# The reciprocal roots of a Mamba stage's norms: from ScalarE and VectorE to powers on GpSimd

## The chip, the cores and the metric

The kernel runs on one core of a Trainium2 chip. The core has five engines, each with an instruction queue of its own: TensorE (PE in the profile, PEld for its weight loads), VectorE (DVE), ScalarE (ACT), GpSimd (POOL) and SyncE (SP), which only issues transfers here. The engines meet at semaphores: an instruction raises one when it is done, and an engine stands still at a wait until the count is there. The metric is the time of one execution in microseconds on the device, as the median of several runs.

## The reference

The program computes two layers on x of 4 sequences with 512 tokens of 512 features: a Mamba-2 block, a mixture of 32 experts, an attention and a low-rank mixture, each behind a layer norm and with a residual. The change lies in the Mamba block and in the layer norm ahead of it. Cut to what matters:

```python
def _layernorm(x, axis=-1, eps=1e-05):
    m = jnp.mean(x, axis=axis, keepdims=True)
    v = jnp.var(x, axis=axis, keepdims=True)
    return (x - m) / jnp.sqrt(v + eps)

# Mamba block, on u = _layernorm(x)
zxbcdt = u @ W_in.T                      # z, xBC, dt
xBC = silu(conv over 4 tokens(xBC) + conv_b);  x, B, C = split(xBC)
dt = softplus(dt + dt_bias)
y = _chunked_scan(x, dt, -exp(A_log), B, C, D)
y = y * silu(z)
yg = y.reshape(b, l, NGROUPS, NORM_GS)   # 8 groups of 128
rstd = rsqrt(mean(yg * yg, axis=-1) + 1e-5)
y = (yg * rstd).reshape(b, l, D_INNER) * norm_weight
x = x + y @ W_out.T
```

## The kernel before, in words

The stages follow one another: `mamba` (the first 755 us of the profile), `router`, `experts`, `attention`, `low_rank`. Each engine has its program written out by hand, and semaphores alone set the order between engines; there is no planner.

The Mamba stage goes through the sequences b = 0 to 3. For each it transposes the normalised rows (L485), projects the step sizes (L496), projects and convolves the 12 channel tiles (TensorE L509, ScalarE L283, L286 and L290, VectorE L381), and then goes through four chunks c = 0 to 3 of 128 tokens. In a chunk, TensorE's queue holds in this order: the gate's projection (L541), the decay scores (L550, read from V), sums (L555), the products of B and C (L559), the transposes of the *previous* chunk's normalised output (L466), the state's part of the output (L570), the previous chunk's output product (L473), the diagonal part (L579) and the new state (L585).

- ScalarE applies silu to the gate (L305), takes the root for the previous chunk's group norm (`group_root`, L257; at c = 2 also `root`, L253, for the next sequence's layer norm), then the exponentials of the decays (L314, L320), and copies the transposed output (`turned`, L263). For the last chunk of a sequence the root stands after the next sequence's four copies of the transposed input (L269). Silu, Sqrt and Exp each have a table that is loaded ahead of them (ACT_TABLE_LOAD).
- VectorE's queue for a chunk: layer-norm statistics of the next sequence (c = 0 and 1: two tiles each with L337 and L338; at the end of c = 1 L340) or its normalised rows (c = 2 and 3: two L346 each, at c = 2 behind the reciprocal L345); masked products Gm (L398, two halves, which L570 waits for, since it writes the banks that they read); decays times Gm (L402); xdec (L407); the residual (L351); the output sum T (L413, L417); the state S (L422, L424); and, after GpSimd's part of T, the group norm: squares (L432), sums (L434), mean plus epsilon (L436, raises `gn_var`), a wait for the root (`gn_sd`), the reciprocal (L438) and the normalised output (L441, raises `yn_ready` for L466). So the group norm of chunk c runs while TensorE is at the start of chunk c + 1, and the layer-norm work and Gm of chunk c + 1 stand right behind it in VectorE's queue. b = 3 has no layer-norm work.
- GpSimd's queue for a chunk: xdt and xD (L233, two products each), V of the next chunk (L221), then T + xD (L243) and, as the chunk's last product, T times the gate (L246). Right behind L246 stand xdt and xD of the next chunk.

Of the kernel before, what the change touches and what calls it, by code (L numbers as in the profile page):

```python
# [17 lines left out]
ALU = mybir.AluOpType  # L18
# [3 lines left out]
P = 128  # L22
# [63 lines left out]
def mamba(nc, io, xs, cst, tbl, zi, dr):  # L86
# [3 lines left out]
    with ExitStack() as ctx:  # L90
# [38 lines left out]
        T = sb("T", [P, HEADS, HD])  # L129
        sq = sb("sq", [P, D_INNER])  # L130
        gn = sb("gn", [P, 4, GROUPS])
        yT = sb("yT", [P, KI, P])
        ps = ctx.enter_context(nc.psum_tensor("a_ps", [P, 8, 512], F32))

        cst_ld, tbl_ld, small_ld, cleared = sem("cst_ld"), sem("tbl_ld"), sem("small_ld"), sem("cleared")
        x0_ld, x_ld, dt_ld, z_ld = sem("x0_ld"), sem("x_ld"), sem("dt_ld"), sem("z_ld")
        xbc_ld = [sem(f"xbc_ld{i}") for i in range(MT // W_TILES)]
        prep, tap_ready = sem("prep"), sem("tap_ready")
        neg_a = sem("neg_a")
        w_out_ready = sem("w_out_ready")  # L140
        step = sem("step")
# [37 lines left out]
        def is_at(b, place):  # L179
            return isinstance(b, int) and b == place  # L180
# [28 lines left out]

        @block.gpsimd  # L210
        def _(eng):
            eng.wait_ge(small_ld, 7 * 16)
            eng.wait_ge(cst_ld, 16)
            with eng.Fori(0, SEQS) as b:
                def decay_rows(c):

                    if c == 0:
                        eng.wait_ge(dA_ready, b + 1)

                    eng.wait_ge(seg_ps, b * (4 * TPS) + 4 * c)  # L220
                    eng.tensor_tensor(V[:, :, :], spread(dA[:, c, :].unsqueeze(2), [P, HEADS, P]),  # L221
                                      spread(after.unsqueeze(1), [P, HEADS, P]), ALU.mult).then_inc(v_ready, 1)

                decay_rows(0)
                for c in range(TPS):
                    eng.wait_ge(xb_ready, b * TPS + c + 1)

                    eng.wait_ge(yd_ps, b * TPS + c)
                    for out, by, ready in ((xdt, dt[:, c, :], xdt_ready), (xD, hv[:, 2, :], xd_ready)):
                        for g in range(XG):  # L230
                            heads = HEADS // XG
                            src = xB[:, c, g * P:(g + 1) * P].rearrange("p (j d) -> p j d", d=HD)
                            eng.tensor_tensor(  # L233
                                out[:, g * heads:(g + 1) * heads, :].rearrange("p (r j) d -> p r j d", j=2),
                                spread(src.unsqueeze(1), [P, heads // 2, 2, HD]),
                                spread(by[:, g * heads:(g + 1) * heads].rearrange("p (r j) -> p r j", j=2)
                                       .unsqueeze(3), [P, heads // 2, 2, HD]), ALU.mult).then_inc(ready, 1)
                    if c + 1 < TPS:
                        decay_rows(c + 1)

                    eng.wait_ge(t_ready, b * TPS + c + 1)
                    eng.wait_ge(xd_ready, b * (2 * TPS) + 2 * c + 2)
                    eng.tensor_tensor(T[:, :, :], T[:, :, :], xD[:, :, :], ALU.add).then_inc(pstep, 1)  # L243
                    eng.wait_ge(pstep, b * TPS + c + 1)
                    eng.wait_ge(z_ready, b * (2 * TPS) + 2 * c + 2)
                    eng.tensor_tensor(T[:, :, :], T[:, :, :], zs[:, c % 2, :].rearrange("p (h d) -> p h d", d=HD),  # L246
                                      ALU.mult).then_inc(y_ready, 1)

        @block.scalar
        def _(eng):  # L250
            def root(b):
                eng.wait_ge(ln_var, b + 1)
                eng.activation(sd[:, 1, :], sd[:, 0, :], ACT.Sqrt).then_inc(ln_sd, 1)  # L253

            def group_root(b, c):
                eng.wait_ge(gn_var, b * TPS + c + 1)
                eng.activation(gn[:, 2, :], gn[:, 1, :], ACT.Sqrt).then_inc(gn_sd, 1)  # L257

            def turned(b, c):

                for j in range(2):
                    eng.wait_ge(yT_ps, b * (2 * TPS) + 2 * c + j + 1)
                    eng.activation(yT[:, 4 * j:4 * j + 4, :], ps[:, 4 + j, :].rearrange("p (k n) -> p k n", k=4),  # L263
                                   ACT.Copy).then_inc(yT_ready, 1)

            def sequence(b):
                for t in range(TPS):
                    eng.wait_ge(xT_ps, b * TPS + t + 1)
                    eng.activation(xnT[:, :, chunk(t)], ps[:, 6 + t % 2, :].rearrange("p (k n) -> p k n", k=KD),  # L269
                                   ACT.Copy).then_inc(xT_ready, 1)  # L270
                if not is_at(b, 0):
                    group_root(b - 1, TPS - 1)
                if is_at(b, 0):
                    eng.wait_ge(small_ld, 7 * 16)
                    eng.activation(hv[:, 1, :], hv[:, 1, :], ACT.Exp).then_inc(neg_a, 1)
                eng.wait_ge(dt_abs, b + 1)
                eng.activation(sp[:, 2, :], sp[:, 1, :], ACT.Exp, scale=-1.0).then_inc(dt_exp, 1)
                for m in range(MT + 1):
                    if m < MT:
                        eng.wait_ge(xbc_ps, b * MT + m + 1)  # L280

                        eng.wait_ge(conv_done, b * MT + max(m - 1, 0))
                        eng.activation(raw[:, m % 2, TAPS - 1:], ps[:, 2 + m % 4, :], ACT.Copy).then_inc(raw_ready, 1)  # L283

                        eng.wait_ge(raw_ready, b * MT + m + 1)
                        eng.activation(acc[:, m % 2, :], raw[:, m % 2, 0:SEQ], ACT.Identity, bias=cb[:, m:m + 1],  # L286
                                       scale=cw[:, m, 0:1]).then_inc(tap_ready, 1)
                    if m >= 1:
                        eng.wait_ge(conv_done, b * MT + m)
                        eng.activation(xc[:, m - 1, :], acc[:, (m - 1) % 2, :], ACT.Silu).then_inc(xc_ready, 1)  # L290
                if is_at(b, 0):
                    for k in range(KI):
                        eng.activation(w_out[:, k, :], w_out[:, k, :], ACT.Copy, scale=nw[:, k:k + 1])\
                           .then_inc(w_out_ready, 1)
                else:
                    turned(b - 1, TPS - 1)
                for c in range(TPS):
                    eng.wait_ge(xb_ps, b * TPS + c + 1)
                    eng.activation(xB[:, c, :], ps[:, 6 + c % 2, :], ACT.Copy).then_inc(xb_ready, 1)
                for c in range(TPS):  # L300

                    eng.wait_ge(y_ready, b * TPS + max(c - 1, 0))
                    for j in range(2):
                        eng.wait_ge(z_ps, b * (2 * TPS) + 2 * c + j + 1)
                        eng.activation(zs[:, c % 2, 512 * j:512 * j + 512], ps[:, j, :], ACT.Silu).then_inc(z_ready, 1)  # L305
                    if c >= 1:
                        group_root(b, c - 1)
                    if c == NORM_AT and not is_at(b, SEQS - 1):
                        root(b + 1)

                    eng.wait_ge(yd_ps, b * TPS + c)
                    for j in range(4):
                        eng.wait_ge(seg_ps, b * (4 * TPS) + 4 * c + j + 1)
                        eng.activation(E[:, 4 * j:4 * j + 4, :], ps[:, 2 + j, :].rearrange("p (h l) -> p h l", h=4),  # L314
                                       ACT.Exp).then_inc(e_ready, 1)
                    eng.wait_ge(sums_ps, b * TPS + c + 1)

                    eng.wait_ge(yo_used, b * TPS + c)
                    eng.wait_ge(s_ready, b * TPS + c)
                    eng.activation(ex[:, :, :], ps[:, 1, 0:3 * HEADS].rearrange("p (a h) -> p a h", a=3),  # L320
                                   ACT.Exp).then_inc(ex_ready, 1)
                    if c >= 1:
                        turned(b, c - 1)

            root(0)
            sequences(eng, sequence)
            group_root(SEQS - 1, TPS - 1)
            turned(SEQS - 1, TPS - 1)

        @block.vector  # L330
        def _(eng):
# [10 lines left out]
            def normal(b, t, chain):  # L342
                if t == 0:
                    eng.wait_ge(ln_sd, b + 1)
                    chain.done(eng.reciprocal(sd[:, 2, :], sd[:, 1, :]))  # L345
                eng.tensor_scalar(xn[:, t, :], xs[:, b * TPS + t, :], mv[:, t, 0:1], sd[:, 2, t:t + 1],  # L346
                                  ALU.subtract, ALU.mult).then_inc(xn_ready, 1)

# [4 lines left out]
            def sequence(b):  # L353
# [35 lines left out]
                for c in range(TPS):  # L389
# [45 lines left out]
                                                 AX_X, ALU.add))  # L435
                    eng.tensor_scalar(gn[:, 1, :], gn[:, 0, :], 1.0 / P, SSM_EPS, ALU.mult, ALU.add).then_inc(gn_var, 1)  # L436
                    eng.wait_ge(gn_sd, b * TPS + c + 1)
                    chain.done(eng.reciprocal(gn[:, 3, :], gn[:, 2, :]))  # L438

                    eng.wait_ge(yT_ps, b * (2 * TPS) + 2 * c)  # L440
                    eng.tensor_tensor(sq[:, :].rearrange("p (g d) -> p g d", g=GROUPS), Tg,  # L441
# [2002 lines left out]
```

## Time and profile before

Median of three runs: 2884.4 us (2881.6 to 2886.1).

| | |
|---|---|
| profiled execution, its own time | 2886.61 us |
| its span | 2884.5 us |
| busy, TensorE / VectorE / ScalarE / GpSimd | 2686.9 / 1577.7 / 1191.6 / 790.8 us |
| share of the span | 93% / 55% / 41% / 27% |
| mean granted clock of TensorE | 0.961 |
| of it, 0 to 755 us (Mamba): busy in the same order | 674.3 / 439.2 / 260.3 / 226.7 us |

Busy times add up the instructions of an engine; idle time of an engine matters only where another waits for it. In the rows below, a line such as L398 is a line of the kernel; `a<-b,c` is what is written and what is read; `x2` is two instructions of one kind merged into one row, with the time from the start of the first to the end of the second; the bracket at the end is the idle time of that engine just before, and what ended it. A duration runs from an instruction's start to its end, and holds whatever it stood inside.

### The profile page before, as it was taken

How to read it: one execution, taken by the hardware profiler on the slowest of the kernel's cores; microseconds unless marked ns; L12 is line 12 of the kernel's file. 1: busy time of each engine (PE TensorE's matmuls, PEld its weight loads, DVE VectorE, ACT ScalarE, POOL GpSimd, SP SyncE). 2: the span in 40 equal slices, each digit the busy share in tenths (PEclk: the TensorE clock that was granted, in tenths of full speed). 3: DMA queues.
4: the chain of work that ended last, by engine and by line, in shares of the span. 5: the costliest groups of instructions: out<-in, count | busy, mean ns of one | idle time of the engine just before them, and what ended most of it. 6: DMA issues, size and time to landing. Idle time of an engine off the chain costs nothing. (4 is left out here: it accounts for less than half of the span.)

```text
span 2884.5 us, 39331 instructions
## 1 busy us (share of the span) xinstructions
PE 2686.9 (93%) x13858; PEld 2121.5 (74%) x13858; DVE 1577.7 (55%) x2917; ACT 1191.6 (41%) x2348; POOL 790.8 (27%) x837
## 2 busy tenths in 40 slices
PE   7899999999599969999999999699999999999799
PEld 4565656656477759999999999577777787787577
DVE  5565755646544334444444555256666656666564
ACT  4333342333222224444444555255555555555331
POOL 0431414324034434444444544211111111111000
PEclk9999999999699979999999999899999999999989
DMA  5000000000200047777777887632232322221011
GB/s 214 1 1 1 1 0 0 0 0 1 76 30 30 30 160 180 210 197 180 212 190 200 236 234 212 212 123 97 103 103 89 103 89 103 90 100 59 5 40 44
DMA packets 139181, 285.11 MB, mean 99 GB/s; under 512 B 29580, under 2 KB 46732, under 8 KB 138988
## 3 DMA queue, kind: packets, MB, share of 16 engines
q1 hardware_dynamic: 108300, 219.17, 22.1%
q0 software_dynamic: 28608, 59.89, 10.3%
q10 hardware_dynamic: 2128, 4.19, 0.4%
q8 instruction: 81, 1.33, 0.2%
q14 instruction: 64, 0.52, 0.1%
HBM read 219.68 MB, written 66.88 MB: 99 GB/s over the span
## 5 line engine op out<-in xcount | busy, mean ns | idle before, releaser
L1361 PE MATMUL e_ps<-e_w_hi,e_x_hi 128*128 128x352 f32 x912 | 314.4, 345 | 0.0
L1362 PE MATMUL e_ps<-e_w_lo,e_x_hi 128*128 128x352 f32 x912 | 296.7, 325 | 0.0
L1363 PE MATMUL e_ps<-e_w_hi,e_x_lo 128*128 128x352 f32 x912 | 295.4, 324 | 0.0
L1668 ACT ACTIVATE t_pr<-t_ps,t_nb,t_rs 128x128 f32<-128x128 f32 (+3 forms) x256 | 156.8, 616 | 260.8 <-DVE t_nb L1785 260.7
L1188 POOL DMA_INDIRECT x_rows<-e_yo,e_idxa x114 | 182.7, 1603 | 32.2 <-POOL e_idxa L1187 32.2
L1919 PE MATMUL t_ps<-t_w_hi,t_x_hi 128*128 128x512 f32 (+1 forms) x512 | 181.9, 355 | 6.8 <-ACT t_qr L1633 5.4
L1979 PE MATMUL t_ps<-t_kT,t_qT 128*128 128x512 f32 (+3 forms) x512 | 177.3, 445 | 3.3 <-issue 3.3
L1240 ACT ACTIVATE e_x_hi<-e_ps 128x512 fp32r<-128x512 f32 x114 | 68.1, 598 | 267.9 <-PE e_ps L1355 267.9
L509 PE MATMUL a_ps<-a_xnT,a_w_in 128*128 128x512 f32 x384 | 174.6, 618 | 0.0
L1361 PEld LDWEIGHTS e_ps<-e_w_hi,e_x_hi 128*128 128x128 f32 x912 | 173.3, 190 | 0.0
L1921 PE MATMUL t_ps<-t_w_hi,t_x_lo 128*128 128x512 f32 (+1 forms) x512 | 173.2, 338 | 0.0
L1920 PE MATMUL t_ps<-t_w_lo,t_x_hi 128*128 128x512 f32 (+1 forms) x512 | 173.2, 338 | 0.0
L1362 PEld LDWEIGHTS e_ps<-e_w_lo,e_x_hi 128*128 128x128 f32 x912 | 172.9, 190 | 0.0
L1363 PEld LDWEIGHTS e_ps<-e_w_hi,e_x_lo 128*128 128x128 f32 x912 | 172.0, 189 | 0.0
L1307 DVE TENSOR_TENSOR e_h_lo<-e_ps,e_h_hi 128x384 fp32r<-128x384 f32 x114 | 63.6, 558 | 166.3 <-ACT e_h_hi L1255 166.3
L509 PEld LDWEIGHTS a_ps<-a_xnT,a_w_in 128*128 128x128 f32 x384 | 76.1, 199 | 95.4 <-issue 95.2
L1302 DVE TENSOR_TENSOR e_x_lo<-e_ps,e_x_hi 128x512 fp32r<-128x512 f32 x114 | 78.8, 691 | 122.8 <-ACT e_x_hi L1240 122.8
L1205 POOL DMA_INDIRECT e_xg<-xn_rows,e_idxp x114 | 131.8, 1156 | 35.4 <-issue 25.7
L1805 DVE TENSOR_TENSOR t_pT_lo<-t_ps,t_pT_hi 128x512 fp32r<-128x512 f32 (+1 forms) x176 | 112.3, 638 | 52.4 <-ACT t_pT_hi L1678 52.0
L381 DVE SCALAR_TENSOR_TENSOR a_acc<-a_raw,a_cw,a_acc 128x512 f32<-128x512 f32 x144 | 120.2, 841 | 36.5 <-ACT a_acc L286 33.1
L1582 POOL TENSOR_TENSOR t_ssq<-t_ssq,t_eps 128x4 f32<-128x4 f32 x64 | 12.7, 199 | 459.6 <-DVE t_ssq L1772 459.6
L1361 PE MATMUL e_ps<-e_w_hi,e_h_hi 128*128 128x512 f32 x342 | 134.7, 394 | 1.4 <-DVE e_h_lo L1307 1.4
(330 smaller groups left out, 6874.8 us busy)
## 6 DMA issues: line engine op xcount, KB each, us to landing
t_w_hi<-att_hi SPq DMA_DIRECT2D x32, 1024.0 KB, 5.2
t_w_lo<-att_lo SPq DMA_DIRECT2D x32, 1024.0 KB, 7.5
e_raw_g<-in_w_gate SPq DMA_DIRECT2D x32, 704.0 KB, 4.1
e_raw_u<-in_w_up SPq DMA_DIRECT2D x32, 704.0 KB, 4.1
e_raw_d<-in_w_down SPq DMA_DIRECT2D x32, 512.0 KB, 4.0
e_a_raw<-in_w_att SPq DMA_DIRECT2D x16, 640.0 KB, 10.5
att_hi<-e_a_hi SPq DMA_DIRECT2D x16, 640.0 KB, 6.4
att_lo<-e_a_lo SPq DMA_DIRECT2D x16, 640.0 KB, 8.5
```

The costliest lines, as they stand in the source:

```text
L381: ins = eng.scalar_tensor_tensor(acc[:, m % 2, :], raw[:, m % 2, k:k + SEQ], cw[:, m, k:k + 1], acc[:, m % 2, :], ALU.mult, ALU.add)
L509: mm = eng.matmul(ps[:, 2 + m % 4, :], w_in[:, k, c0:c0 + P], xnT[:, k, :], start=(k == 0), stop=(k == KD - 1))
L1188: eng.indirect_dma_start(dr["x"], bass.IndirectOffsetOnAxis(ap=idxa[:, q, c:c + 1], axis=0), yo[:, q, c, :], None, compute_op=ALU.add).the ...
L1205: eng.indirect_dma_start(xg[:, q, k, :], None, dr["xn"], bass.IndirectOffsetOnAxis(ap=idxp[:, q, k:k + 1], axis=0))\
L1361: eng.matmul(out, hi, w_hi[w][:, q, k, :], start=(k == 0), stop=False)
L1362: eng.matmul(out, hi, w_lo[w][:, q, k, :], start=False, stop=False)
L1363: mm = eng.matmul(out, lo, w_hi[w][:, q, k, :], start=False, stop=(k == ks - 1))
L1668: ins = eng.activation(pr[:, (g * NU + u) % PRS, k * w:(k + 1) * w], ps[:, (g * NU + u) % 2, k * w:(k + 1) * w], ACT.Exp, bias=nb[:, c:c + 1],
L1919: eng.matmul(out, xh, wh, start=(k == 0), stop=False)
L1920: eng.matmul(out, xh, wl, start=False, stop=False)
L1921: mm = eng.matmul(out, xl, wh, start=False, stop=(k == ks - 1))
L1979: eng.matmul(ps[:, bank, k * w:(k + 1) * w], qT[:, par, h, chunk(i)], kT[:, par, 0:w], start=True, stop=False)
```

## The change

The roots move from ScalarE to GpSimd, and become the power -0.5, so that the reciprocal on VectorE goes as well. A tile `half` filled with -0.5 is made at the start. GpSimd takes the power of the first layer norm (4 columns) before its loads; then, in each chunk right behind L246, it waits for `gn_var` and takes the power of the group norm (8 columns); at c = 1, if there is a next sequence, it also takes the power of its layer norm (4 columns). The loop over sequences on GpSimd is now a loop over three and a written-out last one.

```diff
         @block.gpsimd
         def _(eng):
+            def root(b):
+                eng.wait_ge(ln_var, b + 1)
+                eng.tensor_tensor(sd[:, 2, :], sd[:, 0, :], half[:, 0:TPS], ALU.pow).then_inc(ln_sd, 1)
+
+            eng.memset(half[:, :], -0.5).then_inc(half_ready, 1)
+            eng.wait_ge(half_ready, 1)
+            root(0)
             eng.wait_ge(small_ld, 7 * 16)
             eng.wait_ge(cst_ld, 16)
-            with eng.Fori(0, SEQS) as b:
+            def sequence(b, last):
...
                     eng.tensor_tensor(T[:, :, :], T[:, :, :], zs[:, c % 2, :].rearrange("p (h d) -> p h d", d=HD),
                                       ALU.mult).then_inc(y_ready, 1)
+                    eng.wait_ge(gn_var, b * TPS + c + 1)
+                    eng.tensor_tensor(gn[:, 3, :], gn[:, 1, :], half[:, :], ALU.pow).then_inc(gn_sd, 1)
+                    if c == NORM_AT - 1 and not last:
+                        root(b + 1)
+
+            with eng.Fori(0, SEQS - 1) as b:
+                sequence(b, False)
+            sequence(SEQS - 1, True)
         @block.scalar
         def _(eng):
-            def root(b):
-                eng.wait_ge(ln_var, b + 1)
-                eng.activation(sd[:, 1, :], sd[:, 0, :], ACT.Sqrt).then_inc(ln_sd, 1)
-
-            def group_root(b, c):
-                eng.wait_ge(gn_var, b * TPS + c + 1)
-                eng.activation(gn[:, 2, :], gn[:, 1, :], ACT.Sqrt).then_inc(gn_sd, 1)
...
-                if not is_at(b, 0):
-                    group_root(b - 1, TPS - 1)
...
-                    if c >= 1:
-                        group_root(b, c - 1)
-                    if c == NORM_AT and not is_at(b, SEQS - 1):
-                        root(b + 1)
...
-            root(0)
             sequences(eng, sequence)
-            group_root(SEQS - 1, TPS - 1)
...
         @block.vector
...
                     eng.wait_ge(ln_sd, b + 1)
-                    chain.done(eng.reciprocal(sd[:, 2, :], sd[:, 1, :]))
...
                     eng.wait_ge(gn_sd, b * TPS + c + 1)
-                    chain.done(eng.reciprocal(gn[:, 3, :], gn[:, 2, :]))
```

## Rows read from the trace of the kernel before

Chunk names in the headings follow TensorE: the group norm seen in the stretch of c is that of chunk c - 1, and b counts the sequences.

**Rows 1.** Waits (engine, line, waited for: us in total, times, longest us), 0 to 755 us.

```profile
DVE a_acc L381 <- ACT a_acc L286: 33.1, 33, 1.1
...
PE a_ps L570 <- DVE a_Gm L398: 14.0, 6, 2.7
...
PE a_ps L466 <- ACT a_E L314: 1.8, 10, 0.2
```

**Rows 2.** Groups by line in 0 to 755 us (columns as part 5 of the page).

```profile
L257 ACT ACT_TABLE_LOAD x16 | 20.5, 1283 | 0.3
```

**Rows 3.** Timeline of c = 1, b = 2 (start us, us, engine, what, [idle before <- releaser]).

```profile
466.87 3.02 POOL L233 TENSOR_TENSOR a_xdt<-a_xB,a_dt 128x512 f32<-128x512 f32 x2
...
466.94 2.05 DVE L432 TENSOR_TENSOR a_sq<-a_T 128x1024 f32<-128x1024 f32 x1 [1.00 <-POOL a_T L246]
...
469.86 2.04 POOL L233 TENSOR_TENSOR a_xD<-a_xB,a_hv 128x512 f32<-128x512 f32 x2
...
470.28 0.64 DVE L436 TENSOR_SCALAR a_gn<-a_gn 128x8 f32<-128x8 f32 x1
...
471.44 1.54 DVE L441 TENSOR_TENSOR a_sq<-a_T,a_gn 128x1024 f32<-128x1024 f32 x1
...
472.06 4.38 POOL L221 TENSOR_TENSOR a_V<-a_dA,cst 128x2048 f32<-128x2048 f32 x1 [0.17 <-PE a_ps L550]
...
474.90 1.57 DVE L340 TENSOR_SCALAR a_sd<-a_mv 128x4 f32<-128x4 f32 x1
...
476.39 1.27 DVE L398 TENSOR_TENSOR a_Gm<-a_ps,cst 128x512 f32<-128x512 f32 x2
...
477.71 3.68 PE L570 MATMUL a_ps<-a_S,a_xc 128*128 128x128 f32 x16 [2.02 <-DVE a_Gm L398]
...
488.10 3.68 PE L579 MATMUL a_ps<-a_xdt,a_E 128*128 128x64 f32 x32
```

**Rows 4.** Timeline of c = 2, b = 2.

```profile
498.94 2.05 DVE L432 TENSOR_TENSOR a_sq<-a_T 128x1024 f32<-128x1024 f32 x1 [0.99 <-POOL a_T L246]
...
504.07 4.37 POOL L221 TENSOR_TENSOR a_V<-a_dA,cst 128x2048 f32<-128x2048 f32 x1 [0.18 <-PE a_ps L550]
...
505.10 4.08 DVE L346 TENSOR_SCALAR a_xn<-xs,a_mv,a_sd 128x512 f32 x2
...
510.43 2.05 PE L570 MATMUL a_ps<-a_S,a_xc 128*128 128x128 f32 x16 [2.65 <-DVE a_Gm L398]
```

**Rows 5.** Timeline of c = 3, b = 2.

```profile
530.03 2.04 DVE L432 TENSOR_TENSOR a_sq<-a_T 128x1024 f32<-128x1024 f32 x1 [0.99 <-POOL a_T L246]
...
538.62 1.95 PE L570 MATMUL a_ps<-a_S,a_xc 128*128 128x128 f32 x16
```

**Rows 6.** Groups by line and form on GpSimd over the whole run.

```profile
L1583 POOL TENSOR_TENSOR t_rs<-t_ssq,t_half 128x4 f32<-128x4 f32 x64 | 64.5, 1007 | 5.0
...
L1572 POOL TENSOR_TENSOR t_sd<-t_sd,t_half 128x1 f32<-128x1 f32 x4 | 2.2, 560 | 0.3
```

**Rows 7.** Timeline of GpSimd, and of VectorE, in attention.

```profile
2003.34 1.01 POOL L1572 TENSOR_TENSOR t_sd<-t_sd,t_half 128x4 f32<-128x4 f32 x1
...
2003.78 0.42 DVE L1796 TENSOR_SCALAR t_pr<-t_pr,t_rinv 128x384 f32<-128x384 f32 x1
```

**Rows 8.** Timeline of the last chunk, c = 3 of b = 3.

```profile
731.12 1.23 DVE L432 TENSOR_TENSOR a_sq<-a_T 128x1024 f32<-128x1024 f32 x1 [3.88 <-POOL a_T L246]
...
733.63 0.17 DVE L436 TENSOR_SCALAR a_gn<-a_gn 128x8 f32<-128x8 f32 x1
...
734.31 1.23 DVE L441 TENSOR_TENSOR a_sq<-a_T,a_gn 128x1024 f32<-128x1024 f32 x1
```

**Rows 9.** Timeline of the start.

```profile
10.19 0.17 DVE L340 TENSOR_SCALAR a_sd<-a_mv 128x4 f32<-128x4 f32 x1
...
10.84 1.92 DVE L346 TENSOR_SCALAR a_xn<-xs,a_mv,a_sd 128x512 f32<-128x512 f32 x4
```

**Rows 10.** Stretch table (us, busy us by engine (instructions), granted clock, DMA, GB/s).

```profile
477.70:481.20 3.50, 3.48 (x16) 3.49 (x17) 3.43 (x2) 0.00 (x0) 0.00 (x0) 0.51 0.00 0
```

More of the change, by code:

```diff
@@ L131, in mamba @@
         gn = sb("gn", [P, 4, GROUPS])
+        half = sb("half", [P, GROUPS])
         yT = sb("yT", [P, KI, P])
@@ L137, in mamba @@
         xbc_ld = [sem(f"xbc_ld{i}") for i in range(MT // W_TILES)]
-        prep, tap_ready = sem("prep"), sem("tap_ready")
+        prep, tap_ready, half_ready = sem("prep"), sem("tap_ready"), sem("half_ready")
         neg_a = sem("neg_a")
```

## The prediction

> **What bounds the kernel now.** I read the busy table first: TensorE leads with 93% of the span, so an edit on ScalarE, VectorE or GpSimd counts only where TensorE waits for it. The edited code runs in the Mamba stage alone, the first 755 us. Its table of waits says who holds TensorE there [rows 1]: the transposes L466 wait for ScalarE's exponentials (L314) ten times, 1.8 us in all, so ScalarE's detour over the root is nearly free; the state product L570 waits six times, 14.0 us in all, for VectorE's masked Gm (L398). The six are chunks c = 1 and c = 2 of the sequences b = 0, 1, 2, which also prepare the next sequence's layer norm; b = 3 prepares none. Then I read one such chunk in the timeline. Before L398 VectorE squares (L432), sums, scales (L436), waits for the root, normalises (L441) and does layer-norm work [rows 3]; TensorE stands 2.02 us until Gm is there.
>
> The same rows show a second fact. GpSimd's product xdt starts at 466.87 and VectorE's L432 at 466.94; L432 then takes 2.05 us, against 1.23 us where GpSimd is idle [rows 8]. L436 takes 0.64 against 0.17, ending as a product of xD ends; the row scaling L346 (both of its products) takes 4.08 us and ends 0.7 us after GpSimd's 4.37 us V does [rows 4], against 1.92 us for four at the start [rows 9]. So products with two inputs in SBUF, and the row scalings, stand while a GpSimd product runs, and get in before the next one.
>
> **The change part by part.**
>
> *ScalarE.* Sixteen group roots and their table loads go, 1.283 us each [rows 2]. Exp now starts when its scores are there, and L466's wait of about 0.15 us goes. In b = 3 that reaches TensorE's path three times: -0.5 us. In the other chunks L570 still waits for Gm, so it is worth nothing.
>
> *The price of a power.* The trace has powers on GpSimd in attention: 1007 ns for 4 columns, 560 ns for one [rows 6], so 149 ns a further column and 1.60 us for the 8 of a group norm. Bounds: 1.01 us (no dearer than 4) and 2.01 us (twice 4). I take 1.60, on the line through both rows. From L436's end to L441's start there were 0.51 us, root and reciprocal included [rows 8]; both hand-overs lie inside that, and I give them 0.2 us. The new gap is 1.8: +1.3 us.
>
> *What stands beside it.* GpSimd now stays at the root, so the four products of xdt and xD start behind it and no longer beside L432 and L436. From L432's start to L436's end there are then 2.68 us, as in the last chunk [rows 8], instead of 3.98 [rows 3]: -1.3 us. The power therefore ends 4.43 us after L432's start, and L441 starts at 471.4 as before. What was gained ahead of the root pays for it; the products come later instead, beside L441 and the layer norm.
>
> xdt is the next instruction on GpSimd, and I let it win the race against L441 as it won against L432: L441 takes 2.05 us and not 1.54. The pair xdt takes 3.02 us, each xD 1.02 [rows 3].
>
> - c = 1: L441 ends at 473.45; L340 comes 1.92 us after it (as before, the statistics between are unchanged) at 475.4, as GpSimd takes its fourth product, and ends with it at 476.4: before, V held it to 476.47. Change 0; -0.9 if it comes just ahead.
> - c = 2: the layer norm's power, 1.01 us, follows the group norm's. L432 started at 498.94 [rows 4], the first power ends at 503.4, the second at 504.4. L441 runs meanwhile, to 504.65. Then xdt (1.0), a row scaling (0.5, as in rows 9), xdt, a row scaling: L398 starts at 507.6 and, with 1.27 for its two products, ends at 508.9; L570 started at 510.43, after 2.65 us of waiting. Change -1.5; -2.5 if both scalings go in one visit.
> - c = 3: V is not there, and L570 did not wait before the change [rows 5]. Now the power ends at 534.45, L441 at 536.55 behind an xdt, the second xdt at 537.45; a scaling to 537.95, an xD to 538.95, the second scaling to 539.45, L398 to 540.7. L570 started at 538.62: +2.1; +1.05 if both scalings go together.
>
> Sum of a sequence: 0 - 1.5 + 2.1 = +0.6, three times: +1.8 us.
>
> Whether the second power holds VectorE is a question of its own. In attention a row scaling of VectorE (L1796) starts 0.44 us into a power and ends 0.15 us before the power does [rows 7]: a power does not hold it. *The Trainium skill, "SBUF — State Buffer", section "Who interferes with whom", says that GpSimd and VectorE share a port pair as a lock kept for the whole instruction, and that the second one fully blocks. The products agree, the power does not. By the page L441 of c = 2 would stand until 504.4, and the sum would be 3 x 0.75 = 2.2 us higher; I go by the row.*
>
> *Queues behind the wait.* Behind the root on GpSimd stand xdt, xD and the next chunk's V. V starts at 476.4 in c = 1 and, 4.4 us long at most, ends by 481; its reader is the next chunk's decay product, near 500. xdt is read by L407 and L579. VectorE's L402 and L407 may stand behind V until 481, but L579 starts at 488.10 [rows 3], as TensorE has its output product first. So this costs 0, with some us in hand; beyond them it would be one for one.
>
> *Between sequences* VectorE's step-size chain starts 1.3 us later, and the convolution with it; VectorE idles there 33.1 us in 33 waits [rows 1], so the lag is made up in two tiles. Cost 0, at most 3 x 1.3.
>
> *First and last.* At the start nothing covers the root: from L340's end to L346 0.48 us [rows 9], now 1.0 + 0.2: +0.7. At the end the gap is bare too, as GpSimd had nothing to collide with: +1.3.
>
> Sum: 0.7 + 1.3 - 0.5 + 1.8 = +3.3 us on the profiled execution's 2886.6 us (span 2884.5). The median of the runs, 2884.4, lies 2.2 lower; from it 2887.7. With the group norm's power at its bounds, ten places (the end, and c = 1, 2 and 3 of three sequences) move by -0.6 or +0.4 each: the sum is then -2.7 or +7.3.
>
> **The rivals.**
> *Port kept for the pair (0.20).* Both scalings in one visit: a sequence gives 0 - 2.5 + 1.05 = -1.45, the sum 1.5 - 4.35 = -2.8, so 2881.6. For it: nothing waits between the two. Against: the port passed to the other engine at each meeting in rows 3.
> *Pauses that also cost the clock (0.20).* In c = 1 of b = 2 the 2.02 us pause [rows 3] is followed by a stretch at a granted clock of 0.51, the lower level, 1.2 GHz [rows 10], and the state product takes 3.68 us instead of 2.05: 1.63. After the 2.65 us of rows 4 it is not. The change puts a new pause of 2 us into c = 3 of three sequences. If each is followed by that, +4.9: 2892.6. It decides from two of the three on (3.3 + 3.3 is over 5.8). A power of 2.01 us leads to the same side, 2891.7.
> *The table loads count (0.04).* If ScalarE's path were TensorE's, 16 x 1.283 = 20.5 us would go: 2864. Rows 1 speak against it, 1.8 us of waits. *The Trainium skill, "ScalarE: Activation LUTs", section "What ACT_TABLE_LOAD costs", puts a switch of set at about 2.66 us with its drain; by that, on the path, 42.6 us would go: 2842. The trace agrees on the load.*
> *It does not do what it says (0.04):* loads stay where they are, and only the powers are added. As loads are nearly free, 3.3 + 0.5: 2888.2.
>
> **How the numbers follow.** Forecast 2887.7 (0.52). Within 0.2% of the time, 5.8 us (2878.6 to 2890.2), is about what a measurement of this kernel can tell from no change. Faster: the table loads' 0.04 and 0.06 of the pair's 0.20, if the power is also cheap: 0.10. Slower: the clock's 0.20, and 0.02 from the forecast's upper end: 0.22. Same: 0.68. The range runs from 2879.0 (the pair with a cheaper power) to 2893.0 (the clock's case).
>
> **What would show it.** Right: the power on 8 columns near 1.6 us; L432 at 1.23 and L436 at 0.17 in every chunk; L441 near 2.05 in c = 1 and 3; L570 waiting for Gm about as long in c = 1, a micro-second and a half less in c = 2, and about 2 us in c = 3, where it did not wait; L441 of the last chunk 1.3 us later after L436. Wrong: no wait in c = 3, or one beyond 3 us; L314 still behind a wait for VectorE; a power of 8 columns outside 1.0 to 2.0; TensorE waiting for L407 or L402.

## The result and the profile after

The changed kernel takes 2879.41 us, the median of 16 runs (2874.56 to 2887.06). The kernel before, timed beside it, takes 2887.64 us (16 runs, 2881.6 to 2893.62); its first three runs, 2884.4, were on the low side. The ratio is 0.9971, 95% interval 0.9964 to 0.9978: 8.2 us faster, where 3.3 us slower was forecast.

| | before | after |
|---|---|---|
| profiled execution, its own time | 2886.61 us | 2884.22 us |
| its span | 2884.5 us | 2882.4 us |
| busy, TensorE / VectorE / ScalarE / GpSimd | 2686.9 / 1577.7 / 1191.6 / 790.8 | 2682.5 / 1584.6 / 1164.1 / 825.6 |
| mean granted clock of TensorE | 0.961 | 0.962 |
| end of the Mamba stage | 754.84 us | 749.33 us |
| wait of the state product L570 for Gm | 14.0 us in 6 | 13.9 us in 9 |

The one profiled execution of the changed kernel is on the slow side of its runs; up to the end of the Mamba stage, the only stage that was edited, it is 5.5 us ahead.

The lines of the changed kernel: the group norm's power is L259, the layer norm's L216; xdt and xD L243, V L231. VectorE's square is L433 (was L432), scale L437 (L436), row scaling L347 (L346), eps and variance L342 (L340), Gm L399 (L398). L441, L466, L570 and L579 keep their numbers. First, the groups by line on GpSimd and the two waits that the change is about (waits: engine, waiting line <- releaser: us in all, times, longest):

```profile
L259 POOL TENSOR_TENSOR a_gn<-a_gn,a_half 128x8 f32<-128x8 f32 x16 | 26.3, 1643 | 44.8 <-DVE a_gn L437 44.8
L216 POOL TENSOR_TENSOR a_sd<-a_sd,a_half 128x4 f32<-128x4 f32 x4 | 4.0, 1008 | 9.6 <-DVE a_sd L342 9.6
```

```profile
DVE a_sq L441 <- POOL a_gn L259: 28.1, 16, 1.8
...
PE a_ps L570 <- DVE a_Gm L399: 13.9, 9, 2.3
```

The power on 8 columns takes 1643 ns; 1.60 us had been read off [rows 6]. Every group norm stands 1.75 us for it. TensorE waits as long as before, but in nine pauses and not in six. How that came about stands in the timeline of the three chunks of b = 2 that [rows 3 to 5] show of before. c = 1:

```profile
465.58 1.23 DVE L433 TENSOR_TENSOR a_sq<-a_T 128x1024 f32<-128x1024 f32 x1 [0.99 <-POOL a_T L256]
...
468.09 0.17 DVE L437 TENSOR_SCALAR a_gn<-a_gn 128x8 f32<-128x8 f32 x1
468.35 1.65 POOL L259 TENSOR_TENSOR a_gn<-a_gn,a_half 128x8 f32<-128x8 f32 x1 [2.80 <-DVE a_gn L437]
...
469.96 3.02 POOL L243 TENSOR_TENSOR a_xdt<-a_xB,a_dt 128x512 f32<-128x512 f32 x2
470.03 2.06 DVE L441 TENSOR_TENSOR a_sq<-a_T,a_gn 128x1024 f32<-128x1024 f32 x1 [1.76 <-POOL a_gn L259]
...
472.94 2.04 POOL L243 TENSOR_TENSOR a_xD<-a_xB,a_hv 128x512 f32<-128x512 f32 x2
...
474.01 1.00 DVE L342 TENSOR_SCALAR a_sd<-a_mv 128x4 f32<-128x4 f32 x1
...
476.25 2.05 PE L570 MATMUL a_ps<-a_S,a_xc 128*128 128x128 f32 x16 [2.31 <-DVE a_Gm L399]
```

c = 2:

```profile
500.22 1.01 POOL L216 TENSOR_TENSOR a_sd<-a_sd,a_half 128x4 f32<-128x4 f32 x1
500.29 1.23 DVE L441 TENSOR_TENSOR a_sq<-a_T,a_gn 128x1024 f32<-128x1024 f32 x1 [1.75 <-POOL a_gn L259]
501.20 2.40 POOL L243 TENSOR_TENSOR a_xdt<-a_xB,a_dt 128x512 f32<-128x512 f32 x2
501.43 2.45 DVE L347 TENSOR_SCALAR a_xn<-xs,a_mv,a_sd 128x512 f32 x2
...
503.80 1.27 DVE L399 TENSOR_TENSOR a_Gm<-a_ps,cst 128x512 f32<-128x512 f32 x2
...
505.13 2.05 PE L570 MATMUL a_ps<-a_S,a_xc 128*128 128x128 f32 x16 [0.90 <-DVE a_Gm L399]
```

c = 3, with the two row scalings L347 and the two products xD each in a row of its own, as an `x2` row hides what ran between its two instructions:

```profile
531.16 1.26 DVE L347 TENSOR_SCALAR a_xn<-xs,a_mv,a_sd 128x512 f32 x1
532.10 1.22 POOL L243 TENSOR_TENSOR a_xD<-a_xB,a_hv 128x512 f32<-128x512 f32 x1
532.34 1.26 DVE L347 TENSOR_SCALAR a_xn<-xs,a_mv,a_sd 128x512 f32 x1
533.28 1.22 POOL L243 TENSOR_TENSOR a_xD<-a_xB,a_hv 128x512 f32<-128x512 f32 x1
533.52 1.27 DVE L399 TENSOR_TENSOR a_Gm<-a_ps,cst 128x512 f32<-128x512 f32 x2
...
534.86 2.05 PE L570 MATMUL a_ps<-a_S,a_xc 128*128 128x128 f32 x16 [1.74 <-DVE a_Gm L399]
```

The reader is to see four things. The square takes 1.23 us, and no longer 2.05, as GpSimd stands at the power. xdt starts 0.07 us ahead of L441 and makes it take 2.06 us. In c = 2 the layer norm's power runs beside L441, which takes its bare 1.23 us: a power does not hold VectorE. And in c = 3 scalings and products take turns: each scaling takes 1.26 us, where four took 1.92 in [rows 9], because it stands until the product ahead of it is through, and each product takes 1.22 us, where an xD took 1.02 in [rows 3]. The start and the last chunk have nothing that hides a power (timeline of the changed kernel, against [rows 9] and [rows 8]):

```profile
10.09 0.17 DVE L342 TENSOR_SCALAR a_sd<-a_mv 128x4 f32<-128x4 f32 x1
10.41 1.01 POOL L216 TENSOR_TENSOR a_sd<-a_sd,a_half 128x4 f32<-128x4 f32 x1 [9.56 <-DVE a_sd L342]
11.45 1.91 DVE L347 TENSOR_SCALAR a_xn<-xs,a_mv,a_sd 128x512 f32<-128x512 f32 x4 [1.19 <-POOL a_sd L216]
```

```profile
728.11 0.17 DVE L437 TENSOR_SCALAR a_gn<-a_gn 128x8 f32<-128x8 f32 x1
728.36 1.64 POOL L259 TENSOR_TENSOR a_gn<-a_gn,a_half 128x8 f32<-128x8 f32 x1 [2.80 <-DVE a_gn L437]
730.03 1.23 DVE L441 TENSOR_TENSOR a_sq<-a_T,a_gn 128x1024 f32<-128x1024 f32 x1 [1.75 <-POOL a_gn L259]
```

Last the stretches, from one chunk's first matmul (L541) to the next one's: c = 1, 2, 3 of b = 2 and the end of the stage from the last L541 on. Columns: window, length, busy us (instructions) of TensorE, its weight loads, VectorE, ScalarE, GpSimd, then the granted clock. The kernel before:

```profile
461.38:493.39 32.01, 29.83 (x147) 20.80 (x146) 20.88 (x19) 8.51 (x13) 14.94 (x8) 0.95 0.00 0
493.39:524.48 31.09, 28.20 (x148) 19.16 (x146) 21.81 (x17) 8.60 (x14) 14.91 (x8) 1.00 0.00 0
524.48:550.79 26.31, 26.16 (x143) 18.31 (x142) 17.43 (x15) 7.22 (x12) 10.43 (x6) 1.00 0.00 0
698.37:754.84 56.47, 38.28 (x167) 23.95 (x165) 23.47 (x21) 11.19 (x17) 15.10 (x8) 0.81 0.00 1
```

The changed kernel:

```profile
460.02:490.30 30.28, 27.97 (x147) 19.13 (x146) 21.43 (x18) 7.21 (x11) 15.78 (x9) 1.00 0.00 0
490.30:519.18 28.88, 27.98 (x147) 19.13 (x146) 22.07 (x15) 7.21 (x11) 18.35 (x10) 1.00 0.00 0
519.18:547.13 27.95, 26.21 (x143) 18.31 (x142) 17.81 (x14) 5.92 (x10) 12.45 (x7) 1.00 0.00 1
693.12:749.33 56.21, 37.30 (x167) 23.65 (x165) 23.06 (x19) 8.21 (x13) 18.32 (x10) 0.84 0.00 0
```

The chunk c = 1 of before has 1.6 us of half clock in it [rows 10]; without it, in b = 1, it takes 30.38. So, with the clock left aside, the path gives: c = 1 -1.06 in b = 0 (30.39 to 29.33) and -0.10 in b = 1 and 2; c = 2 three times -2.22 (31.10 to 28.88); c = 3 three times +1.64 (26.31 to 27.95); b = 3 -0.6 in all (28.09 to 27.89 in c = 1 and 2, and the same -0.20 from L541 to L579 in the last chunk); start +0.64 (L541 of the first chunk at 79.95 for 79.31); end +1.16 (from L579's start to L466's 15.60 for 14.44). Together -1.8 us. Of the other 3.7 of the stage's 5.5, 1.6 are clock in the chunk above. At the end the last output product L473 takes 9.06 us for 9.99, at a granted clock of 0.78 for 0.71, which is 0.9, and the next stage starts 0.3 sooner behind it. The stretches from the L541 of c = 3 to that of the next sequence take 94.36, 95.90 and 95.75 us before and 97.64, 96.19 and 96.19 now; without the +1.64 of c = 3 that is 1.6 more behind b = 0 and 1.4 and 1.2 less behind b = 1 and 2, 0.9 less in all. These differences stand in all three traces of either kernel (e5, e11, e4 and e12 below), but for the start, of which more below, and the half-clock chunk, which e5 has twice.

The same split can be made for whole runs: span times mean granted clock is the time at full clock, the rest is lost to the lower level. It is worked out, and takes it that half clock costs in proportion, as where L570 takes 3.68 us for 2.05; a run's clock has three digits, some 3 us, so only means over many runs are used, here with their standard errors. It also counts lower clock as lost where TensorE stands idle. Where an experiment is set against before below, it is against the runs of before on the same chip (2769.5 and 115.9 us for e1 to e4, 2772.0 and 115.4 for e5 to e8, 2771.7 and 115.4 for e9 to e12).

| kernel | runs | time at full clock | lost to half clock |
|---|---|---|---|
| before | 87 | 2771.3 ± 0.3 | 115.5 ± 0.4 |
| changed | 32 | 2770.3 ± 0.5 | 108.0 ± 0.6 |
| e3, e10 (before, six pauses filled) | 23 | 2770.4 ± 0.6 | 111.4 ± 0.8 |
| e6 (changed, pauses filled) | 11 | 2771.9 ± 0.7 | 110.3 ± 0.9 |
| e7 (before, six pauses longer) | 8 | 2777.1 ± 1.0 | 119.1 ± 1.4 |
| e1 (before, GpSimd held to the root) | 6 | 2764.6 ± 1.2 | 105.2 ± 0.7 |
| e2 (before, GpSimd held to the end of the norm) | 6 | 2755.5 ± 0.9 | 107.4 ± 1.5 |
| e8 (changed, held likewise) | 5 | 2762.9 ± 1.5 | 103.8 ± 1.4 |
| e9 (e2, one pause a sequence filled) | 5 | 2761.8 ± 1.2 | 97.2 ± 1.8 |

The change moves the time at full clock by 1.0 us and the loss by 7.5. Even the 1.0 is no path. In some executions the small matmuls at the start (L496) take 6.98 us though no lower clock is on record there, in others 4.86 with a stretch of half clock on record. The first L541 of the changed kernel then starts at 79.95 us with a mean clock of 0.95 (its first trace), or at 77.83 with 0.91 (e4): some 5 us more in the one column, 3 less in the other. The runs fall into two heaps the same way, under and above 2770 us at full clock, and the six traces of the two kernels lie in the heap that their start says. The kernel before has 32 and 55 runs in them, the changed one 17 and 15. Heap by heap the time at full clock is the same, 2767.7 and 2767.8 us, 2773.4 and 2773.2, and the loss falls from 117.7 to 109.7 and from 114.2 to 106.2, by 8.0 in both. Nearly all of the gain is clock; why the -1.8 us of the rows do not show in the time at full clock is open.

### The profile page after: what moved, and what is told of

The parts are those of the page before. It is cut to its first block and busy times, and to the rows that moved or that the text cites. A ratio compares the mean times of both kernels' runs of the same rounds, so it can differ in the third digit from the quotient of the medians.

```text
span 2882.4 us, 39278 instructions
## 1 busy us (share of the span) xinstructions
PE 2682.5 (93%) x13858; PEld 2119.0 (74%) x13858; DVE 1584.6 (55%) x2897; ACT 1164.1 (40%) x2309; POOL 825.6 (29%) x858
```

## The experiments

Three theories stood against each other. *Order*: GpSimd, held at the power, no longer runs its products beside VectorE's group norm. *ScalarE*: sixteen roots and table loads left it. *Clock*: TensorE's longest pauses became shorter (2.65 us in c = 2, now 0.90), so that it was granted its full clock longer.

**e1: order alone.** The kernel before, with one wait in GpSimd's loop, after L246; roots and loads stay where they were.

```
                                       ALU.mult).then_inc(y_ready, 1)
+                    eng.wait_ge(gn_sd, b * TPS + c + 1)
```

> The kernel before, with one line more: GpSimd waits for the root's semaphore (gn_sd) behind L246, so xdt, xD and V start behind the group norm's root as they do in the changed kernel, while the roots and their table loads stay on ScalarE. Order theory (the gain comes from GpSimd's products no longer running beside VectorE's group norm and layer-norm work, and the power is only a price of 1.2 us): L432 at 1.23 and L436 at 0.17 us; the root ends about 0.7 us sooner than the power did; L570 starts earlier than before by about 0.7 us in c = 1, 2.6 in c = 2, and later by 1.0 in c = 3 of three sequences, L466 waits go in b = 3; start and end unchanged: -7 to -8 us, faster than before by 0.2 to 0.35%, at or below the changed kernel. ScalarE theory (the gain comes from the sixteen roots and loads that leave ScalarE): no gain here, within 0.1% of before. Clock theory (shorter TensorE pauses keep the granted clock): a gain with a higher mean clock.

2871.01 us, ratio 0.9946 (0.9931 to 0.9961). With every load of ScalarE kept, the gain is twice that of the change: the ScalarE theory falls. The gain is also twice what the order theory gave. Of its 16 us 5 lie in the time at full clock, somewhat under the 7 to 8 expected (chunks of 29.74, 29.20 and 27.42 us in b = 1 for 30.38, 31.10 and 26.31), and 11 in the loss, which the order theory had not.

**e2: GpSimd held to the end of the norm.**

```
+                    eng.wait_ge(yn_ready, b * TPS + c + 1)
```

> The kernel before, but GpSimd waits behind L246 until VectorE's normalised output (L441, yn_ready) is done; roots and loads stay on ScalarE. Order theory: L441 at 1.23 us and ending at about the time where it started before, row scalings L346 and L340 before V and mostly before xD; L570 starts about 2 us earlier in c = 1, 2.6 in c = 2 and as before in c = 3: -13 to -15 us, 0.45 to 0.5% faster than before and clearly faster than the changed kernel. It costs if V or xdt come too late: then L579 or L585 of TensorE waits. ScalarE theory: no gain. Clock theory: a gain only as far as the pauses shrink, with the clock up.

2864.31 us, ratio 0.9921 (0.9907 to 0.9935): 23 us, of which 14 at full clock, as expected, and 8.5 of clock. Its timeline, c = 1 of b = 2 (VectorE's lines here are L437, L442 and L399; ScalarE's root L258; xdt L233):

```profile
454.71 1.28 ACT L258 ACT_TABLE_LOAD   x1
455.10 0.17 DVE L437 TENSOR_SCALAR a_gn<-a_gn 128x8 f32<-128x8 f32 x1
456.00 0.21 ACT L258 ACTIVATE a_gn<-a_gn 128x8 f32<-128x8 f32 x1
...
456.48 1.23 DVE L442 TENSOR_TENSOR a_sq<-a_T,a_gn 128x1024 f32<-128x1024 f32 x1
...
457.92 2.04 POOL L233 TENSOR_TENSOR a_xdt<-a_xB,a_dt 128x512 f32<-128x512 f32 x2 [5.37 <-DVE a_sq L442]
...
459.91 1.27 DVE L399 TENSOR_TENSOR a_Gm<-a_ps,cst 128x512 f32<-128x512 f32 x2
```

L442 is bare, the layer norm's work behind it runs beside xdt alone, and Gm starts 7.33 us after the square (at 452.58) where the changed kernel needs 9.34. The root itself is not 0.2 us here: its table load ends at 455.99, behind ScalarE's Silu, so from L437's end to L442's start there are 1.21 us. With GpSimd held in either way, then, the power's 1.75 us is 0.54 more than the root.

**e3: idle work in the pauses of before.** Twelve transposes of the identity ahead of L570 in c = 1 and c = 2 of b < 3.

```
+                    if c in (1, 2) and not is_at(b, SEQS - 1):
+                        for k in range(12):
+                            eng.transpose(ps[:, 2, chunk(k % 4)], ident, ident)
```

> The kernel before, with twelve idle transposes (identity into a bank that is free there) between L466 and L570 in c = 1 and c = 2 of b = 0, 1, 2, some 1.4 us of TensorE work inside pauses of 2.0 to 2.65 us; nothing of the path changes. Clock theory (what the changed kernel gains beyond its path is the clock that falls after pauses of 2 us and more): the pauses shrink to 0.6 to 1.2 us, the stretch at half clock after c = 1 of b = 2 and its likes go, the mean clock rises by 0.001 to 0.002, -3 to -5 us. Order theory: 0, within 0.1%.

2883.05 us, ratio 0.9988 (0.9978 to 0.9997). The chunks keep their path lengths (30.38, 31.10, 26.30 us), none has a stretch at half clock, and the loss is 4 us smaller, as the clock theory had it. Beside the six chunks the traces of filled pauses (e3, e10) also differ between the sequences: 96.2 us behind b = 0 for 94.4, 94.3 behind b = 1 for 95.9.

**e4: the changed kernel beside them.**

> The changed kernel once more beside the three, for the same chip and a second trace. All theories: 0.997 of before. Order theory: L570's pauses as in its first trace (1.35 or 2.3 us in c = 1, 0.9 in c = 2, 1.74 in c = 3). Clock theory: mean clock 0.002 above before's, and in the Mamba stage fewer stretches at half clock than in the kernel before.

2881.71 us, ratio 0.9972 (0.9959 to 0.9984).

**e5 and e11: the kernel before, two more traces; e12: the changed one.**

> The kernel before, unchanged, for a second trace of where the granted clock falls. Measured so far: time x mean clock gives 2769.5 us at full clock for the kernel before and 2771.1 and 2769.0 for the changed one, and 116 against 107 to 109 us lost to half clock, so nearly all of the gain would be clock. Clock theory: of the six TensorE pauses ahead of the inter-chunk products of c = 1 and c = 2 (2.0 and 2.65 us, three sequences) two to four carry a stretch near half clock, and the chunk is 1.6 us longer there (one of six in the first trace). Rival (the gain is in the order of the work and the clock differs elsewhere): none or one of six, all chunks of c = 1 at 30.4 and c = 2 at 31.1 us.

> The kernel before, unchanged, for a third trace. Two traces showed three of twelve pauses with a half-clock stretch of 1.6 us, all three in c = 1. If the pauses cost what the first filling gave back (4 us), two or three of the six carry one here; if the traces hold, one or two.

> The changed kernel, unchanged, for a third trace. Two traces (and that of its filled form) showed no half-clock stretch in any chunk of c = 1 to 3, though c = 1 still pauses 2.3 us in two sequences. If the order of the work kept the clock: none again. If it was chance, one of the nine chunks carries one, and is 1.6 us longer.

2888.33, 2890.55 and 2879.81 us (ratios 0.9998, 1.0006 and 0.9969). The kernel before loses 1.6 us in c = 1 of b = 2 in every one of three traces, and in e5 in b = 0 too, which makes two of the six pauses, the least that the clock theory of e5 expected; the end of the stage is the same to 0.01 us in all three. c = 1 and 2 of b = 2 in e11:

```profile
461.76:493.77 32.01, 29.83 (x148) 20.80 (x147) 20.88 (x19) 8.51 (x13) 14.94 (x8) 0.95 0.00 0
493.77:524.86 31.09, 28.19 (x147) 19.16 (x146) 21.82 (x17) 8.60 (x14) 14.92 (x8) 1.00 0.00 0
```

The changed kernel shows no such chunk in three traces. So the stretch is no accident of one execution. In e11 it is one of six, the second case of its expectation: four stretches of 1.6 us in three traces are 2.2 us an execution, and not the 4 that the filling gave back.

**e6: idle work in the pauses of the changed kernel** (12, 6 and 12 transposes in c = 1, 2, 3).

```
+                    if c >= 1 and not is_at(b, SEQS - 1):
+                        for k in range((0, 12, 6, 12)[c]):
+                            eng.transpose(ps[:, 2, chunk(k % 4)], ident, ident)
```

> The changed kernel with idle transposes of the identity filling the TensorE pauses ahead of the inter-chunk products (12, 6 and 12 of them in c = 1, 2 and 3). The chunks keep their lengths (30.3, 28.9, 27.95 us). Clock theory, by which the pauses of 2.3 us that are left in c = 1 still cost some half-clock stretches: 2 to 4 us under the changed kernel, ratio to before 0.996, the loss to half clock 105 us instead of 108. Rival (what is left of pauses costs nothing, or the gain is no matter of the clock): the same as the changed kernel, 0.9972.

2884.13 us, ratio 0.9983 (0.9973 to 0.9992): no better than the changed kernel, and if anything 3 us worse. The expectation of 2 to 4 us less missed, and the rival comes closer: no clock is seen to come back from the pauses of 0.9 to 2.3 us that the change leaves.

**e7: longer pauses in the kernel before.**

```
+                    if c in (1, 2) and not is_at(b, SEQS - 1):
+                        chain.done(eng.memset(T[:, :, :], 0.0))
                     for j in range(2):
                         eng.wait_ge(g_ps, b * (2 * TPS) + 2 * c + j + 1)
```

> The kernel before with one clearing of T (0.9 us by the trace, 128 x 1024 f32 on VectorE; T is dead there) ahead of the mask products of c = 1 and c = 2 of three sequences, so that six pauses are 0.9 us longer (2.9 and 3.5 us). Path alone: six times 0.9 = 5.4 us, 2893. Clock theory: the pauses now nearly always carry a half-clock stretch of 1.6 us, so three more of the six do: another 5 us, 2898, with the loss to half clock at 121 us against 116. Rival (pauses do not set the clock): 2893 and a loss of 116.

2898.26 us, ratio 1.0031 (1.0019 to 1.0043). This is the time that the clock theory gave, but the time does not decide: the wait at L572 is 21.6 us for 14.0 at L570, 7.6 longer and not the expected 5.4, and the 2890.04 us of before on that chip and 7.6 are already 2897.6. What speaks for the clock is the loss, 119.1 for 115.4, just over two standard errors, and the trace, which is that of the slowest of the eight runs (2903.11 us). All six chunks have a stretch at half clock in it (the wait at the state product, L572 there, then c = 1 and 2 of b = 0 and 1), while two of the three stretches between the sequences are shorter than before, 91.39 and 94.50 us for 95.90 and 95.75:

```profile
PE a_ps L572 <- DVE a_Gm L400: 21.6, 6, 3.9
```

```profile
103.71:136.95 33.24, 29.86 (x147) 20.33 (x146) 22.02 (x20) 8.51 (x13) 14.93 (x8) 0.95 0.00 0
136.95:171.40 34.45, 30.35 (x147) 21.04 (x146) 22.83 (x18) 8.60 (x14) 14.93 (x8) 0.90 0.00 0
287.99:321.32 33.33, 29.86 (x148) 20.37 (x147) 21.89 (x20) 8.51 (x13) 14.95 (x8) 0.95 0.00 0
321.32:355.36 34.04, 29.86 (x147) 20.28 (x146) 22.82 (x18) 8.61 (x14) 14.92 (x8) 0.95 0.00 1
```

**e8: the changed kernel, held as in e2.**

```
                     if c == NORM_AT - 1 and not last:
                         root(b + 1)
+                    eng.wait_ge(yn_ready, b * TPS + c + 1)
```

> The changed kernel, with GpSimd made to wait for the normalized chunk before its next products, as in the kernel that reached 0.9921 with the roots on ScalarE. The two differ in the roots alone. If the power is a price against root and reciprocal (1.64 us against some 0.4 us of ScalarE and reciprocal on the path of c = 1, 2 and 3 of three sequences, plus 0.64 at the start and 1.2 at the end): 2864 + 9 x 0.9 + 1.8 = 2874, ratio 0.9953. If the roots' leaving ScalarE is a gain of its own (16 table loads of 1.28 us): 2862 or less, ratio under 0.992.

2868.69 us, ratio 0.9930 (0.9915 to 0.9944): between the two expectations. Against e2 the chunks of b = 1 take +0.54 in c = 1 (28.81 for 28.27), -0.54 in c = 2 (28.16 for 28.70), where the layer norm's root no longer has to wait for ScalarE, and +0.27 in c = 3; with the start and the end, +0.7 and +1.2, that is 2.7 us for the power itself. The two intervals overlap; that the power is dearer than the root rests on the chunks.

**e9: the best of these, with the one pause filled that all traces show at half clock.** The kernel of e2, with idle transposes ahead of the third block of x transposes of each sequence.

```
+                    if c == 2:
+                        for k in range(70 if is_at(b, 0) else 24):
+                            eng.transpose(ps[:, 2, chunk(k % 4)], ident, ident)
                     if c >= 2:
                         eng.wait_ge(xb_ready, b * TPS + c - 1)
```

> The kernel with GpSimd held until the normalized chunk is written (0.9921), and idle transposes of the identity in the one TensorE pause of each sequence that all traces show at half clock behind it: ahead of the third block of x transposes, 3.3 us (24 transposes, some 2.6 us; in the first sequence 8.2 us, 70 transposes). Clock theory: the half-clock stretch behind that pause (1.6 to 3.4 us in each of four sequences) goes or halves: 5 to 9 us less, 2855 to 2859, ratio 0.9893 to 0.9905, with the time at full clock unchanged at 2756. Rival (pauses filled with idle work do not bring the clock back): 2864 and the same loss, 107 us.

2861.16 us, ratio 0.9909 (0.9895 to 0.9923). The loss falls by 10 us, but the time at full clock is 6 longer than e2's, 4 if the 2 us by which the kernel before differed between the two chips are taken off; the two times are not told apart, and the expected 2855 to 2859 us was missed. The chunks of both have the same lengths (28.26 and 28.71 us in c = 1 and 2), and the two traces differ in the kind of their start, so what the rest of the 6 us is stays open. Where the theory is plainest it holds: in b = 0, from the transposes to the first chunk, and the first chunk itself, e2 and then e9:

```profile
65.23:77.28 12.05, 3.07 (x16) 2.45 (x17) 3.92 (x7) 8.99 (x15) 2.78 (x3) 0.69 0.00 0
77.28:102.31 25.03, 23.61 (x123) 16.52 (x124) 7.42 (x6) 4.65 (x8) 4.99 (x4) 0.88 0.00 1
```

```profile
67.35:78.59 11.24, 9.88 (x86) 9.36 (x87) 3.92 (x7) 8.90 (x15) 1.96 (x2) 1.00 0.01 1
78.59:100.56 21.97, 20.55 (x123) 15.42 (x123) 7.42 (x6) 4.65 (x8) 5.81 (x5) 1.00 0.00 1
```

The idle work brings the clock from 0.69 and 0.88 to 1.00, and the chunk behind it from 25.03 to 21.97 us.

**e10: the six pauses of before filled almost to the end** (17 and 23 transposes in place of 12; 0.17 us of wait is left).

> The kernel before with the six pauses ahead of the inter-chunk products filled almost to the end (17 and 23 idle transposes, where the first filling had 12 and 12 and left 0.7 and 1.35 us). Time at full clock as before. If the six pauses are all of the gain of the changed kernel: the loss falls by 7 to 8 us, 2881, ratio 0.9975. If the first filling had already taken all that they cost: again 4 us less, 0.9986, and the other 3 to 4 us of the gain come from the end of the stage and from elsewhere.

2883.64 us, ratio 0.9984 (0.9975 to 0.9993). Both fillings give the same, 4 us together (111.4 against 115.5): the second case of the expectation. By this the six pauses account for somewhat over half of the 7.5 us.

## Why the prediction was wrong

*What bounds.* Right: TensorE waits at L570 for Gm, and ScalarE's roots are nearly free (e1).

*The price of a power.* Right: 1.64 us for 1.60, bare at the end +1.16 for +1.3, at the start +0.64 for +0.7. In the chunks L441 starts 4.45 us after the square (465.58 to 470.03), where 4.43 was forecast for the power's end and 4.50 stood before [rows 3]. What the root would have cost in a chunk with GpSimd held, 1.21 us (e2), was no part of the forecast.

*What stands beside it.* The order of events came as written: square and scale bare, xdt ahead of L441, the layer norm's power in nobody's way, scalings and products in turns. c = 1 went both ways named, -1.06 once and -0.10 twice, where 0 was taken. The term that was mis-sized is the turn. The forecast let a scaling and a product take 0.5 + 1.0 = 1.5 us; the two scalings of c = 3 end 1.18 us apart (532.42 and 533.60), those of c = 2 as well, as a product takes 1.22 beside a scaling. So c = 2 gave -2.2 for -1.5, and c = 3 cost +1.64 for +2.1. With c = 1 that takes the path from the forecast's +3.3 to -1.8. It is luck that the rival "port kept for the pair" had a sum near that, -2.8: its two scalings in one visit did not happen. It is luck too that 2879.41 lies inside the range, whose lower end stood for that rival with a cheaper power.

The Trainium skill, "SBUF — State Buffer", section "Who interferes with whom", has a GpSimd instruction hold the shared ports from VectorE for its whole length. For products the trace agrees; for the powers L441 of c = 2, bare beside one, decides against it. (By the forecast's own figures that rule would have ended L441 about 1.0 us later, not 0.75.)

*The clock.* This is the main step that failed. The forecast itself put the clock at nothing, and its rival counted only the pauses that the change adds. But the stretch at 0.51 [rows 10] belonged to a pause of the kernel before, and all six of that kernel's pauses were to be reshaped. The gain of giving such a stretch back was in the rows and had no term in the sum, nor a case among the rivals. Measured, the loss to half clock fell by 7.5 us, nearly all of the 8.2. Filling the six pauses gives back about 4 of it (e3, e10). The traces place less: 2.2 us an execution behind those pauses, 0.9 in the last L473 and 0.9 between the sequences; the rest is not placed. Pauses of 1.7 us in c = 3, which the rival priced at +4.9, have no half clock behind them in any chunk of three traces.

That the gain is clock is shown by the runs. Why the changed kernel keeps its clock is not: its pauses are as long in all as before (13.9 us for 14.0), and those of c = 1 in b = 1 and 2 are longer (2.3 us for 2.0).

*Between sequences, queues.* As forecast, no wait is added: TensorE waits 2.3 us in four pauses at L579 for L403, as it did for L402 before, and not for L408; the chains between the sequences are covered.

What stays open is from where on a pause costs clock. Its length alone does not say: 2.0 us in c = 1 were followed by half clock in 4 of 9 cases, 2.65 us in c = 2 in none of 9, 2.3 us in the changed kernel in none of 6, 3.2 to 3.9 us in e7 in 6 of 6. Why the last L473 runs at a higher clock, with a longer pause ahead of it (11.92 for 10.76 us), was not tried.

## What to carry to other kernels

Where two engines share a path to memory, moving the point at which one of them starts its next products can be worth more than the operation that was moved: one wait without any power (e2) gained almost three times what the change did. Split a result into time at full clock and time lost to half clock before explaining it; here the split showed at once that the path had hardly moved. Take apart a row that merges two instructions before reading an order from it: the pairs of c = 2 look like two scalings in one visit, the single times show turns. And when a trace shows a half-clock stretch behind a pause, the sum for an edit that reshapes that pause needs a term for it, in both directions.

## What was not expected of the hardware

Where the granted clock falls comes back from trace to trace: all three of the kernel before have the half-clock chunk in c = 1 of b = 2, never in b = 1 behind the same pause of 2.0 us, and an end of the stage of 56.47 us. Idle transposes raise the granted clock as work does: with 70 of them in the pause (e9) the stretch behind it had 1.00 in place of 0.88. And the price of ScalarE's root hangs on where its table load (1.28 us) stands: from scale to normalising 0.51 us with the load long done, 1.21 behind a Silu.
